# A short convolution of four taps: sixteen products with folded taps on TensorE instead of three projections with taps on VectorE

## The chip, the cores and the metric

One Trainium2 chip, one NeuronCore. The metric is device time in microseconds (us) of one execution of the whole program. The chip's engines run in parallel, each with its own queue in program order: TensorE (PE, matrix products), VectorE (DVE), ScalarE (ACT), GpSimd (POOL), and SyncE (SP), whose queue issues most of the transfers (DMA).

## What is computed

Four layers run one after another on an activation of 8 batches x 512 tokens x 128 channels, held in SBUF as channels x tokens: softmax attention, local attention with a gated feed-forward, a gated delta rule, and a feed-forward with integer weights. Each layer has a layer norm ahead of it and one behind it. The change is in the third. Cut to what matters there, with `x` the normed input of one batch:

```
def short_conv(x, w):                      # w: (128, 4)
    xp = jnp.pad(x, ((0, 0), (3, 0), (0, 0)))
    y = sum((xp[:, t:t + l, :] * w[:, t] for t in range(4)))
    return y * jax.nn.sigmoid(y)
q = short_conv(x @ Wq, conv_q)
k = short_conv(x @ Wk, conv_k)
v = short_conv(x @ Wv, conv_v)
beta, gamma = sigmoid(x @ Wb), sigmoid(x @ Wgamma)
o = delta_rule_chunkwise(l2norm(rotary(q)), l2norm(rotary(k)), v, beta, gamma, chunk=32)
return rmsnorm(o) @ Wo + sigmoid(x @ gate_w + gate_b) * rmsnorm(fractal_mixer(x))
```

Inside the delta rule every chunk of 32 tokens needs a triangular inverse, and a state of 32 x 32 for each head goes from chunk to chunk, 16 chunks one after another.

## The kernel before

The third and fourth layers are one function, `delta_block`, written as a pipeline over the 8 batches. Time is cut into slots. Batch b does a piece of work that is due at slot r in the program's slot 16 b + r, so a period of 16 slots passes between two batches, and some five batches are in the pipeline at once. Each engine has its own loop over the slots (`for n in SLOTS`), and within a slot the order in which the pieces are written. A piece waits on semaphores for its inputs and for its buffers, and everything behind it on its engine waits too. What sets the order around the change is therefore two things: the slot numbers, and the order of the lines inside one slot. There is no other planner.

The stages of one batch, with their slots before the change:

- Layer norm ahead of the layer (slots 0 to 4): `centre` (one product with the centring matrix), `centred` on ACT (copy and square), `variance` (four products of one column), `see_variance` and a chain of eleven small VectorE instructions for the inverse root (`roots`) in slot 1, `spread` (four products that spread the root over the rows) and `normal_x` in slot 4, which writes the normed batch `xp`.
- The short convolution (slots 5 to 15): `project` makes three products of 512 columns (L1662), one each for q, k and v, in two PSUM banks; `newest_tap` on ACT copies each to `acc` with the newest tap as its scale (L1975); `older_taps` on VectorE adds the three older taps, three instructions for each projection, nine in all (L2241); `turn_tile` transposes `acc` by TensorE into tokens x channels, three transposes (L1671) and a product of nine columns for the gates (L1672) for each of four tiles of 128 tokens, in slots 10, 11, 13 and 14 (`TILE_SLOT`). One slot after each of them come `sigmoids` on ACT and `gate` on VectorE (L2254), which writes the tile of q, k and v.
- The fractal mixer on VectorE (`mixer`, L2226 and L2229) in slot 10.
- Rotation and norms (slots 16 to 21): `turn_by_cos`, `rotate` on POOL (slot 16, for batch 1 slot 11), `add_half`, `add_base`, `squares`, `norms`, `weights`, `turn_k`, `turn_q`.
- Products inside the chunks (`grams`, slot 21; `make_a`, slot 22), the triangular elimination on POOL (slots 25 to 35) with a transfer through DRAM ahead of it and one behind it, `values`, `by_w`, `add_in` (slots 39 to 41), with `make_qp` and `make_mt` on VectorE.
- The scan (slots 42 to 48): fourteen steps, two in each slot. A step is four small products (L1765) and one VectorE instruction that writes the next state (`step`, L2333), each waiting for the other.
- Outputs (`outputs_within`, L1775, slot 49; `outputs_before`, slot 50), their norm, the output projection and the norm behind the layer (`make_y`, slot 55), and from slot 59 on the fourth layer: `d_centre` (L1852), `d_variance` (L1858), its `roots`, `d_spread`, three pairs of `d_gate` and `d_up` (L1876, L1885), `d_down` (L1891), and the same norm once more.

The VectorE part of the convolution that goes away:

```
for k in range(1, TAPS):
    ins = dve.scalar_tensor_tensor(out=acc[:, j, k:S], in0=ps[:, C0 + j % 2, 0:S - k],
                                   scalar=w.conv[:, j, TAPS - 1 - k:TAPS - k], in1=acc[:, j, k:S], ...)
```

## Time and profile before

| | before |
|---|---|
| three runs | 2071.3, 2079.08 and 2083.05 us; the middle one is the median |
| the profiled execution | 2074.18 us, with a span of 2072.2 us between its first and last instruction |
| busy share of the span | PE 81%, VectorE 68%, ACT 47%, POOL 37% |
| mean granted TensorE clock | 0.852 of full speed |

A row of a busy view gives, for a stretch of time, how long each engine was busy and with how many instructions; "PEclk" is the share of full speed that TensorE's clock was granted, 1.00 for 2.4 GHz and 0.50 for 1.2 GHz. A product of 32-bit numbers stands in the trace as two instructions, each with its own load of weights. The chain of waits follows the work that ended last back from its end: each piece on it is what the next piece waited for. The delta pipeline is the stretch from 1397 us to the end.

### The profile page before, as it was taken

The numbers are of one execution on the slowest core, as the hardware profiler recorded it, in microseconds if no ns is written. First come the engines' busy times: TensorE is split into PE (matmuls) and PEld (weight loads), VectorE is DVE, ScalarE is ACT, GpSimd is POOL, SyncE is SP. The second block draws the span as 40 slices with busy tenths as digits, with TensorE's granted clock in tenths as the row PEclk, the third lists the DMA queues.
The fourth block names the chain that finished last, engine by engine and source line by source line (L and its number), as shares of the span: only waits on it lengthen the run. The fifth ranks groups of instructions, "written<-read, shape, count | busy, mean of one in ns | idle before, by whom it ended". The sixth has DMA issues, their size and how long they took to land. (4 is left out here: it accounts for less than half of the span.)

```text
span 2072.2 us, 43715 instructions
## 1 busy us (share of the span) xinstructions
PE 1686.5 (81%) x17498; PEld 922.3 (45%) x17498; DVE 1400.6 (68%) x2818; ACT 964.6 (47%) x1664; POOL 765.1 (37%) x896
## 2 busy tenths in 40 slices
PE   4789999988678999999999999855568787887665
PEld 2222222222335555555555555533355555655442
DVE  3787787771388788878888887526656766675343
ACT  1377777786135566666666665512122222222111
POOL 2111111100155555555455555201765435444400
PEclk9999999998589999999999999975556675677666
DMA  6222222200012111111111111001010110011000
GB/s 196 63 62 63 63 63 62 63 2 1 11 24 47 29 29 34 29 29 29 34 30 44 37 24 24 11 1 44 21 32 17 33 27 17 22 33 28 17 7 10
DMA packets 89592, 73.25 MB, mean 35 GB/s; under 512 B 59696, under 2 KB 76208, under 8 KB 88368
## 3 DMA queue, kind: packets, MB, share of 16 engines
q1 hardware_dynamic: 87088, 66.27, 13.9%
q10 hardware_dynamic: 2304, 4.20, 0.6%
q8 instruction: 140, 2.29, 0.5%
q14 instruction: 60, 0.49, 0.1%
HBM read 28.11 MB, written 18.87 MB: 23 GB/s over the span
## 5 line engine op out<-in xcount | busy, mean ns | idle before, releaser
L662 DVE TENSOR_REDUCE a_negm<-ps 128x2 f32<-128x1024 f32 x256 | 310.2, 1224 | 97.7 <-PE ps L263 93.2
L489 ACT ACTIVATE a_prob<-ps 128x512 f32<-128x512 f32 x512 | 279.3, 600 | 110.1 <-PE ps L283 106.5
L1263 POOL TENSOR_TENSOR b_prob<-b_prob,b_rden 128x1024 f32<-128x1024 f32 x64 | 121.4, 1897 | 252.1 <-DVE b_rden L1346 252.1
L263 PE MATMUL ps<-a_kst,a_qst 48*128 48x512 bf16 x512 | 164.7, 421 | 28.2 <-DMA a_kst<-a_spill 16.2
L1256 POOL TENSOR_TENSOR b_rot<-b_rot,b_swap 128x1024 f32<-128x1024 f32 x64 | 150.7, 2355 | 92.0 <-DVE b_swap L1316 92.0
L283 PE MATMUL ps<-a_qst,a_kst 51*128 51x512 bf16 x512 | 167.9, 401 | 13.6 <-ACT a_prob L489 9.6
L307 PE MATMUL ps<-a_prob,a_va 128*32 128x512 f32 x1024 | 144.1, 636 | 1.7
L1309 DVE TENSOR_TENSOR b_rot<-ps,b_direct 128x512 f32<-128x512 f32 x128 | 87.9, 686 | 82.6 <-ACT b_sq L1122 81.9
L1250 POOL TENSOR_TENSOR b_rot<-b_rot,b_root 128x1024 f32<-128x1024 f32 x64 | 121.9, 1904 | 53.1 <-DVE b_root_t L1294 53.1
L2180 POOL TENSOR_TENSOR c_rank<-c_own_a,c_own_u 128x126 f32<-128x126 f32 (+22 forms) x248 | 99.7, 402 | 81.6 <-DMA c_own_a<-c_a_rows 63.9
L868 PE MATMUL ps<-b_wqkv,b_h_in 128*128 128x512 f32 x256 | 126.6, 619 | 1.6 <-ACT b_v L1133 1.6
L1167 ACT ACTIVATE b_pT<-ps 128x1024 f32<-128x1024 f32 x64 | 65.5, 1024 | 121.6 <-PE ps L919 121.6
L283 PEld LDWEIGHTS ps<-a_qst,a_kst 51*128 51x128 bf16 x512 | 34.5, 94 | 188.6 <-ACT a_prob L489 166.4
L615 POOL CAST a_mx<-a_negm 128x32 bf16<-128x32 f32 x16 | 3.4, 211 | 303.5 <-DVE a_negm L662 303.5
L2182 POOL TENSOR_TENSOR c_own_u<-c_own_u,c_rank 128x126 f32<-128x126 f32 (+22 forms) x248 | 100.6, 406 | 19.4
L1122 ACT ACTIVATE b_sq<-ps 128x512 f32<-128x512 f32 x128 | 76.6, 600 | 59.6 <-PE ps L868 58.4
L1316 DVE TENSOR_TENSOR b_swap<-ps,b_swap 128x256 f32<-128x256 f32 x256 | 95.5, 415 | 0.0
L2333 DVE TENSOR_TENSOR c_state<-ps,c_N 128x32 f32<-128x32 f32 x112 | 21.2, 189 | 98.4 <-PE ps L1765 98.2
L1140 ACT ACTIVATE b_prob<-b_prob 128x1024 f32<-128x1024 f32 x64 | 67.7, 1057 | 42.9 <-DVE b_prob L1335 42.7
L1332 DVE TENSOR_REDUCE b_low<-ps 128x8 f32<-128x1024 f32 x64 | 77.8, 1216 | 3.9 <-PE ps L904 3.8
L1342 DVE TENSOR_REDUCE b_den<-b_prob 128x8 f32<-128x1024 f32 x64 | 77.6, 1212 | 3.9 <-ACT b_prob L1140 3.9
L1335 DVE TENSOR_TENSOR b_prob<-ps,b_low 128x1024 f32<-128x1024 f32 x64 | 78.4, 1224 | 2.2
(323 smaller groups left out, 3822.3 us busy)
## 6 DMA issues: line engine op xcount, KB each, us to landing
b_past<-b_v SPq DMA_DIRECT2D x16, 512.0 KB, 4.3
a_spill<-a_parts SPq DMA_DIRECT2D x48, 128.0 KB, 2.4
a_qst<-a_spill SPq DMA_DIRECT2D x32, 192.0 KB, 3.6
a_kst<-a_spill SPq DMA_DIRECT2D x32, 192.0 KB, 4.4
b_past<-b_v SPq DMA_DIRECT2D x16, 384.0 KB, 5.8
c_own_a<-c_a_rows SPq DMA_DIRECT2D x16, 256.0 KB, 4.0
a_spill<-a_parts SPq DMA_DIRECT2D x16, 192.0 KB, 2.9
a_spill<-a_parts SPq DMA_DIRECT2D x48, 64.0 KB, 2.1
```

The costliest lines, as they stand in the source:

```text
L263: return pe.matmul(ps[:, SC + 2 * (i % 2) + a, :], qst[stack, b % 2, p, tile(qt)], kst[stack, b % 2, p, :], start=True, stop=True)
L283: up(s.e_ready, pe.matmul(ps[:, EX + a, :], kst[stack, b % 2, p, tile(kt)], qst[stack, b % 2, p, :], start=True, stop=True))
L307: last = pe.matmul(ps[32 * j:32 * j + 32, OUT, :], va[:, b % 3, kt, 4 * g + j, :], prob[:, q % 3, j, :], start=kt == 0, stop=kt == NT - 1)
L489: act.activation(prob[:, q % 3, 2 * (i % 2) + a, :], ps[:, EX + a, :], ACT.Exp).then_inc(s.exp_done.sem, 1)
L662: up(s.maxed, dve.tensor_reduce(negm[:, b % 2, u % NT, :, u // NT], ps[:, lo:lo + 2, :], AX.X, ALU.max, negate=True))
L868: up(s.qk_ready, pe.matmul(ps[:, QK + i, :], h_in[:, j % 2, tile(t)], w[:, i * INNER:(i + 1) * INNER], start=True, stop=True))
L1250: up(s.scaled, pool.tensor_tensor(part, part, by.unsqueeze(2).to_broadcast([P, 2 * H1, HD1]), ALU.mult))
L1256: up(s.added, pool.tensor_tensor(rot[:, n % RING, :], rot[:, n % RING, :], swap[:], ALU.add))
L1263: up(s.weighted, pool.tensor_tensor(part, part, rden[:, n % 2, :].unsqueeze(2).to_broadcast([P, H1, P]), ALU.mult))
L1316: up(s.product, dve.tensor_tensor(dst[:, :, to], src[:, :, fro], w.tab_swap[:, t, i, to].unsqueeze(1).to_broadcast([P, H1, 32]), ALU.mult))
L2180: link(pool, s.ranked, pool.tensor_tensor(part, own_a[:, j, 0:j].unsqueeze(2).to_broadcast([P, j, n]), own_u[:, j, lo:].unsqueeze(1).to_br ...
L2182: up(s.added, pool.tensor_tensor(own_u[:, 0:j, lo:], own_u[:, 0:j, lo:], part, ALU.add))
```

## The change

The convolution's taps are folded into the weights once: `make_taps` on VectorE multiplies the three projections' weights by each tap's row (four instructions, once in the program), and a tap becomes one product of 128 tokens by 384 columns (393 for the newest tap, which carries the gates), with a slice of `xp` that is shifted by the tap's age as the stationary operand. Four taps add up in one PSUM bank for each tile of 128 tokens, so a batch has sixteen such products, one in each of the slots 5 to 20. They come out as tokens x channels. `project`, `newest_tap`, `older_taps`, `turn_tile` and the buffer `acc` go away. `sigmoids` and `gate` stand in slots 9, 13, 17 and 21. Everything behind the convolution is due six slots later, `rotate` in slot 22 for every batch, and the program has 193 slots in place of 188. Some pieces move on their own: `mixer` from slot 10 to 5, the layer norm's `roots` from slot 1 to 3, `mean_gamma` from 24 to 23, `copy_g` from 25 to 24, `square_frac` and the fractal variance from 14 and 15 to 9 and 11. The taps' table is loaded to all 128 partitions (128 x 1536 numbers in place of 128 x 12).

```diff
-    SLOTS = range(PERIOD * (B - 1) + 76)
+    SLOTS = range(PERIOD * (B - 1) + 81)
-    tile_bank = lambda t: C0 + 1 - t % 2
-    TILE_SLOT = (10, 11, 13, 14)
-    gate_slot = lambda b, c: 63 + c
+    gate_slot = lambda b, c: 69 + c
-            def project(b, j):
...
-                up(s.projected, pe.matmul(ps[:, C0 + j % 2, :], w.w3[:, j * P:(j + 1) * P], xp[:, b % 2, PAD:],
-                                          start=True, stop=True))
-            def turn_tile(b, t):
...
-                for j in range(3):
-                    pe.transpose(ps[:, tile_bank(t), j * P:(j + 1) * P], acc[:, j, tile(t)], m.ident[:])
-                up(s.conv, pe.matmul(ps[:, tile_bank(t), 3 * P:GATED], xp[:, b % 2, PAD + t * P:PAD + t * P + P],
-                                     w.gates[:], start=True, stop=True))
+            def tap(b, i):
+                t, k = divmod(i, TAPS)
+                xn = xp[:, b % 2, PAD - k + t * P:PAD - k + t * P + P]
+                if k == 0:
+                    if i == 0:
+                        after(pe, s.ready_taps, 1)
+                        after(pe, s.xn_done, b + 1)
+                    u = NT * b + t
+                    if u >= 2:
+                        after(pe, s.sigm, 3 * (u - 1))
+                        after(pe, s.gated, u - 1)
+                cols = GATED if k == 0 else 3 * P
+                last = pe.matmul(ps[:, C0 + t % 2, 0:cols], xn, w.taps[:, TAPS - 1 - k, 0:cols], start=k == 0,
+                                 stop=k == TAPS - 1)
+                if k == TAPS - 1:
+                    up(s.conv, last)
-                for j in range(3):
-                    for b in due(n, (5, 6, 8)[j]):
-                        project(b, j)
-                for t in range(NT):
-                    for b in due(n, TILE_SLOT[t]):
-                        turn_tile(b, t)
+                for i in range(NT * TAPS):
+                    for b in due(n, 5 + i):
+                        tap(b, i)
-            def newest_tap(b, j):
...
-                act.activation(acc[:, j, :], ps[:, C0 + j % 2, :], ACT.Copy,
-                               scale=w.conv[:, j, TAPS - 1:TAPS]).then_inc(s.first.sem, 1)
-                for b in due_by(n, lambda b: 11 if b == 1 else 16):
+                for b in due(n, 22):
                     rotate(b)
+            def make_taps():
+                dve.wait_ge(m.loaded_taps, 16 * len(w.first_loads))
+                for k in range(TAPS):
+                    up(s.setup if k < TAPS - 1 else s.ready_taps,
+                       dve.tensor_tensor(w.taps[:, k, 0:3 * P], w.w3[:], w.conv[:, k, :], ALU.mult))
                 for b in due(n, 1):
                     see_variance(b)
+                for b in due(n, 3):
                     roots(va, ra, ta, s.root_ln)
+                    if b == 0:
+                        make_taps()
-                for b in due(n, 10):
+                for b in due(n, 5):
                     mixer(b)
-                for j in range(3):
-                    for b in due(n, (6, 7, 9)[j]):
-                        older_taps(b, j)
                 for t in range(NT):
-                    for b in due(n, TILE_SLOT[t] + 1):
+                    for b in due(n, 9 + TAPS * t):
                         gate(b, t)
-    w.first_loads = [(w.w3[:], ins["c_w3"]), (w.conv[:], ins["c_conv"]), (w.gates[:], ins["c_gates"])]
+    w.first_loads = [(w.conv[:], ins["c_conv"].partition_broadcast(P)), (w.w3[:], ins["c_w3"]),
+                     (w.taps[:, TAPS - 1, 3 * P:GATED], ins["c_gates"])]
```

All other numbers of slots behind the convolution grow by six (for example `grams` 21 to 27, the scan 42 to 48, `d_centre` 59 to 65).

On TensorE, the scan of a batch in mid-program before the change. L1765 are the scan's products, L1671 and L1672 a later batch's tile, L1833, L1852 and L1858 pieces of an earlier batch's end:

```order
L1833 MATMUL ps<-ident,c_yn 128x128 x4
L1765 MATMUL ps<-c_state,c_MT 32x32 x8
L1671 MATMUL ps<-ident,c_acc 128x128 x3
L1672 MATMUL ps<-c_w_gates,c_xp 128x9
L1852 MATMUL ps<-x,centre 128x512
L1765 MATMUL ps<-c_state,c_MT 32x32 x8
L1858 MATMUL ps<-mean_col,ln_both 128x1 x4
```

The same place now. L1758 are the scan's products, L1663 the taps, L1635 the variance of a new batch's layer norm; L1826, L1845 and L1851 are the L1833, L1852 and L1858 of above:

```order
L1826 MATMUL ps<-ident,c_yn 128x128 x4
L1758 MATMUL ps<-c_state,c_MT 32x32 x4
L1635 MATMUL ps<-mean_col,ln_both 128x1 x4
L1758 MATMUL ps<-c_state,c_MT 32x32 x4
L1663 MATMUL ps<-c_w_taps,c_xp 128x393
L1845 MATMUL ps<-x,centre 128x512
L1758 MATMUL ps<-c_state,c_MT 32x32 x8
L1663 MATMUL ps<-c_w_taps,c_xp 128x384
L1851 MATMUL ps<-mean_col,ln_both 128x1 x4
```

Before, the new batch's norm stood behind the scan, and four of the scan's seven slots held a tile; now the norm stands between the scan's steps, and a tap stands in each of the seven.

On VectorE, the scan's state writes (L2333) before the change. L2226 and L2229 are the mixer, L2241 the taps:

```order
L2241 SCALAR_TENSOR_TENSOR c_acc<-ps,c_w_conv,c_acc 128x511
L2241 SCALAR_TENSOR_TENSOR c_acc<-ps,c_w_conv,c_acc 128x510
L2241 SCALAR_TENSOR_TENSOR c_acc<-ps,c_w_conv,c_acc 128x509
L2333 TENSOR_TENSOR c_state<-ps,c_N 128x32
L2226 TENSOR_SCALAR c_frac<-c_xp,c_w_frac_own 128x512
L2229 SCALAR_TENSOR_TENSOR c_frac<-c_xp,c_w_frac_w,c_frac 128x512 x4
L2333 TENSOR_TENSOR c_state<-ps,c_N 128x32
L2368 TENSOR_TENSOR x<-x,ps 128x512
```

And now, where L2298 are the state writes, L2187 the last instruction of a chain of roots, L2198 writes `xp`, L2204 and L2207 are the mixer:

```order
L2187 SCALAR_TENSOR_TENSOR c_ra<-c_ta,c_ra 128x4
L2298 TENSOR_TENSOR c_state<-ps,c_N 128x32 x2
L2198 TENSOR_TENSOR c_xp<-ln_both,ps 128x512
L2298 TENSOR_TENSOR c_state<-ps,c_N 128x32 x2
L2372 TENSOR_TENSOR c_d_xn<-ln_both,ps 128x512
L2204 TENSOR_SCALAR c_frac<-c_xp,c_w_frac_own 128x512
L2207 SCALAR_TENSOR_TENSOR c_frac<-c_xp,c_w_frac_w,c_frac 128x512 x4
L2298 TENSOR_TENSOR c_state<-ps,c_N 128x32
L2219 TENSOR_TENSOR c_tok<-ps,c_sg 128x3x128
```

The taps are gone from it. The chain of roots of the layer norm, which stood behind the scan, now stands directly behind the chain of roots of the fourth layer, with both between two state writes.

## Rows read from the trace of the kernel before

**Rows 1.** The page: TensorE's busy tenths and granted clock, 40 slices of the span.

```profile
PE   4789999988678999999999999855568787887665
...
PEclk9999999998589999999999999975556675677666
```

**Rows 2.** Windows: stretch, length, busy us of PE, PEld, DVE, ACT, POOL; PEclk; DMA share, GB/s.

```profile
1672.00:1674.00 2.00, 2.00 (x12) 0.64 (x11) 1.53 (x4) 0.86 (x2) 1.84 (x4) 0.82 0.00 0
1675.00:1740.00 65.00, 51.35 (x995) 38.15 (x995) 44.97 (x139) 16.98 (x41) 27.59 (x65) 0.67 0.13 27
1682.00:1684.00 2.00, 0.11 (x1) 0.11 (x1) 1.82 (x2) 0.72 (x1) 0.00 (x0) 0.74 0.88 86
1692.00:1694.00 2.00, 2.00 (x4) 0.72 (x3) 1.73 (x9) 0.00 (x0) 0.00 (x0) 0.70 0.00 0
1706.00:1708.00 2.00, 1.60 (x84) 1.32 (x72) 1.90 (x5) 0.00 (x0) 1.61 (x6) 0.71 0.03 8
```

**Rows 3.** Line L2254 (gate) in five windows: ns min/median/max, first and last start.

```profile
L2254 DVE TENSOR_TENSOR c_tok<-ps,c_sg x4: 548/550/557, 1425.2 to 1429.8; 128x384 f32<-128x384 f32 x4
L2254 DVE TENSOR_TENSOR c_tok<-ps,c_sg x3: 548/548/548, 1526.1 to 1533.1; 128x384 f32<-128x384 f32 x3
L2254 DVE TENSOR_TENSOR c_tok<-ps,c_sg x1: 548/548/548, 1738.8 to 1738.8; 128x384 f32<-128x384 f32 x1
L2254 DVE TENSOR_TENSOR c_tok<-ps,c_sg x1: 548/548/548, 1810.6 to 1810.6; 128x384 f32<-128x384 f32 x1
L2254 DVE TENSOR_TENSOR c_tok<-ps,c_sg x2: 548/548/548, 1876.3 to 1881.9; 128x384 f32<-128x384 f32 x2
```

**Rows 4.** Groups by line, delta pipeline: busy us, mean ns | idle before, releasers.

```profile
L2241 DVE SCALAR_TENSOR_TENSOR c_acc<-ps,c_w_conv,c_acc 128x511 f32<-128x511 f32 (+2 forms) x72 | 53.6, 747 | 8.6 <-ACT c_acc L1975 6.6
L1975 ACT ACTIVATE c_acc<-ps,c_w_conv 128x512 f32<-128x512 f32 x24 | 16.5, 687 | 63.6 <-PE ps L1662 63.5
L1662 PE MATMUL ps<-c_xp,c_w_w 128*128 128x512 f32 x48 | 38.8, 915 | 8.3 <-DVE c_acc L2241 7.4 <-DVE c_xp L2220 0.9
L1671 PE MATMUL ps<-ident,c_acc 128*128 128x128 f32 x96 | 28.7, 437 | 8.9 <-DVE c_acc L2241 4.8 <-DVE c_tok L2254 4.1
```

**Rows 5.** Chain of waits, 1652 to 1724.5 us: shares by line, then start, us, piece.

```profile
by line: issue 7.5%; PE ps L1852 5.3%; PE ps L1891 5.2%; DVE c_acc L2241 4.4%; DVE c_frac L2229 4.3%; PE ps L1858 3.7%; PE ps L1765 3.1%; PE ps L1876 2.6%; PE ps L1662 2.6%; PE ps L1644 2.6%; PE ps L1671 2.6%; PE ps L1800 2.5%; PE ps L1632
...
1655.37 1.87 PE ps L1858 x8
...
1667.48 1.92 PE ps L1876 x2
...
1697.86 0.86 PE ps L1852 x2
...
1701.36 0.80 PE ps L1858 x8
```

**Rows 6.** The same chain: the marks of one period, and pieces between them.

```profile
1676.01 1.29 PE ps L1775 x82
...
1678.31 0.17 DVE c_va L2214
...
1680.76 1.24 DVE c_qk L2273
...
1717.37 0.18 DVE c_state L2333
1717.56 0.41 DVE c_frac L2226
...
1721.21 0.10 DVE c_state L2333
```

**Rows 7.** Chain of waits of the whole pipeline: the next period's first mark.

```profile
1747.43 1.29 PE ps L1775 x82
```

**Rows 8.** VectorE's timeline, the first batch: start, us, instruction [idle before, releaser].

```profile
1407.61 0.69 DVE L2220 TENSOR_TENSOR c_xp<-ln_both,ps 128x512 f32<-128x512 f32 x1 [2.29 <-PE ps L1644]
```

**Rows 9.** DMA issues, 1385 to 1425 us: KB, median us from issue to landing.

```profile
c_w_eye_u<-in_c_eye_u SPq DMA_DIRECT2D x1, 256.0 KB, 2.7
```

More of the change, by code:

```diff
@@ L2090, in _ @@
                     act.activation(w.mix[:], w.rot[:], ACT.Sigmoid).then_inc(s.ready_act.sem, 1)
-                for b in due(n, 60):
+                for b in due(n, 66):
                     d_centred(b, 0)
@@ L2101, in _ @@
                     d_store(b)
-                for b in due(n, 38):
+                for b in due(n, 44):
                     copy_tt(b)
-                for b in due(n, 39):
+                for b in due(n, 45):
                     copy_uw(b)
-                for b in due(n, 41):
+                for b in due(n, 47):
                     copy_n(b)
@@ L2186, in _ @@
                 for k in range(31):
-                    for b in due(n, 25 + k // 3):
+                    for b in due(n, 31 + k // 3):
                         if k == 0:
@@ L2234, in see_frac @@
                 up(s.f_seen, dve.tensor_scalar(vb[:, 32:36], ps[:, F0, 0:NT], 1.0, 1e-5, ALU.mult, ALU.add))
-            def older_taps(b, j):
-                if b == 0 and j == 0:
-                    dve.wait_ge(m.loaded_taps, 16 * len(w.first_loads))
-                after(dve, s.first, 3 * b + j + 1)
-                for k in range(1, TAPS):
-                    ins = dve.scalar_tensor_tensor(out=acc[:, j, k:S], in0=ps[:, C0 + j % 2, 0:S - k],
-                                                   scalar=w.conv[:, j, TAPS - 1 - k:TAPS - k], in1=acc[:, j, k:S],
-                                                   op0=ALU.mult, op1=ALU.add)
-                    if k < TAPS - 1:
-                        link(dve, s.dve, ins)
-                    else:
-                        up(s.tapped, ins)
             def gate(b, t):
@@ L2425, in _ @@
                 for k in range(7):
-                    for b in due(n, 42 + k):
+                    for b in due(n, 48 + k):
                         step(b, 2 * k + 1)
-                for i, slot in enumerate((lambda b: 61, lambda b: down_slot(b) + 3)):
+                for i, slot in enumerate((lambda b: 67, lambda b: down_slot(b) + 3)):
                     for b in due_by(n, slot):
@@ L2440, in _ @@
                     d_finish(b)
-                for b in due(n, 22):
+                for b in due(n, 28):
                     make_a(b)
                     make_att(b)
-                for b in due(n, 40):
+                for b in due(n, 46):
                     make_qp(b)
```

128 lines of the change are left out of this document (54 added, 74 removed).

## The prediction

> **What bounds the kernel now.** I read the page's slices first. Up to the 27th of 40, TensorE is busy nine tenths and its clock is granted in full; behind that, in the delta pipeline, busy drops to five to eight tenths and the clock to 0.5 to 0.7 [rows 1]. The change touches nothing else, so the sum is made there. In mid-pipeline, 65 us hold 51.4 us of TensorE, 45.0 us of VectorE, 17.0 us of ACT and 27.6 us of POOL, at a mean clock of 0.67 [rows 2]. No engine is full: a period is a path that goes back and forth between engines. The end of one batch's last `gate` to the next one's is 71.8 and 71.3 us late in the pipeline (1738.8, 1810.6, 1881.9) [rows 3]; I use 71.4. From the last gate of the last batch to the end there are 190 us, in which no work of the convolution is left.
>
> The chain of waits cuts a period at three marks: `outputs_within` at 1676.0, the end of the second norm's column products at 1701.4 + 0.8 = 1702.2, the scan's first state write at 1717.4, and `outputs_within` again at 1747.4 [rows 5 to 7]. So the scan stage (I) takes 30.0 us, the outputs and products (II) 26.2, the chunk values and VectorE's norms (III) 15.2: 71.4 together. The clock changes inside: it drops near 1706 and 1682, it rises near 1672 and 1693 [rows 2]. A wide product of 512 columns takes 1.92 us at 1.2 GHz and 0.86 at 2.4 GHz, four one-column products 1.87 and 0.80 [rows 5]. Stage I is nearly all at 1.2 GHz.
>
> **What goes away, for each batch.** VectorE: nine tap instructions, 53.6 / 8 = 6.7 us. ACT: three copies, 16.5 / 8 = 2.1 us, no part of the path by itself. TensorE: three projections, 38.8 / 8 = 4.9 us, twelve transposes, 28.7 / 8 = 3.6 us, and four small gate products [rows 4]. On the path of 72.5 us stand 4.4% of taps, 2.6% of projections and 2.6% of transposes [rows 5]: 3.2 + 1.9 + 1.9 = 7.0 us.
>
> **What is added.** Sixteen products of 384 columns. By the wide product, a tap is 384/512 x 1.92 = 1.44 us at 1.2 GHz and 0.65 at 2.4 GHz: 23 or 10 us for each batch, against some 9 us that leave. TensorE's load grows by 1 to 14 us in a period that leaves it about 15 us idle. So the place of each tap decides. In slots 3, 8, 9, 10, 13, 14 and 15 TensorE waits for something else (a chain of roots, a gate's multiplication, the outputs' norm, ACT's copy of the chunk values), and a tap is hidden there; the one in slot 5 runs beside the mixer. If one of these waits were shorter its tap would cost its 0.65 to 1.44 us. Slots 0, 1, 2, 4, 6, 7, 11 and 12 put it on the path.
>
> **What is moved.** The layer norm and mixer of a new batch, which stood behind the scan, now stand inside it.
>
> Stage I, piece by piece at 1.2 GHz. Slots 0 and 1 on TensorE: centring 1.92, tap 1.44, transposes of y about 1.1 (some four of L1671's), column products 1.87, tap 1.44, second centring 1.92, scan products about 1.2: 10.9 us. Slot 2: tap, column products and two scan steps, 1.44 + 1.87 + 0.5 = 3.8. Slot 3: two chains of roots on VectorE, one behind the other, each 1680.76 - 1678.31 = 2.45 us [rows 6], between two state writes: 5.1 with a write. Slot 4: two spreads, each as wide as a wide product, a tap and two scan products: 1.9 + 1.44 + 1.9 + 0.7 = 5.9. Slot 5: the norm's multiplication 0.7, the mixer 1721.21 - 1717.56 = 3.65 [rows 6], two state writes: 5.0. From the last `gate` to `outputs_within`: gate 0.55, two state writes, two multiplications of the fourth layer, and the wait for its second gate, 4.3. Sum 35.0, 5.0 more than the 30.0 of before.
>
> Stage II: the projections leave (-1.9); the norm's column products and roots leave for stage I (-0.8 - 2.45); the stretch at low clock from 1682 to 1693 should go, because the long root chain no longer delays the multiplication for which TensorE sat idle, and I put half of four us of TensorE there (-2.0, an estimate; 0 if it stays). In come three taps at full clock (+2.0) and two sets of one-column products that change slots (+1.6). Together -3.6.
>
> Stage III: the taps leave (-3.2), but the product behind them was partly beside them and comes out: I take back a quarter. -2.4.
>
> The sum of three stages is 5.0 - 3.6 - 2.4 = -1.0. Stage I was built from pieces without gaps, and the chain of before has 7.5% of "issue", time that no wait explains [rows 5]: 0.075 x 35.0 = +2.6. So a period grows by 1.6 us, with bounds of -1.0 (no gaps) and +6 (below).
>
> The first and last batch: the norm of batch b+1 now comes ahead of the last gate of batch b. That is some 9 us more before the first batches leave and 9 us less in the last period, which has no new norm: 0, with bounds of -6 and +8, as the clock in those stretches can be at either level. Behind the last gate both programs hold the same work for 60 slots, so the five extra slots cost nothing by themselves. At the start, the folding is four instructions of 384 columns, as `gate` has, 4 x 0.55 = 2.2 us [rows 3], in the 2.29 us in which VectorE waits for the first spread [rows 8]: nothing. It waits for the bigger table, 786 KB; by the 256 KB that landed in 2.7 us [rows 9] that is up to 8 us from the pipeline's start, where the first root chain takes as long. 0, at most 3.
>
> **The sum.** Six periods x 1.6 = 10 us: 2074.2 + 10 = 2084 against the profiled execution. The median of the runs is 4.9 us above that execution, so I put the forecast at 2089.
>
> The step on which this hangs most is the clock. The rows show rises behind several wide products in a row and drops behind small ones and idle time [rows 2]. The Trainium skill (TensorE: Matmul & The Clock Gate, Part 1) says that throttled is the default state and that activity releases it; by that rule alone sixteen more wide products would lift the clock, and the time would be that of the first rival. The trace agrees with the direction, not with the amount: TensorE was busy 79% of the period at a mean clock of only 0.67.
>
> **The rivals.** (1) *The clock stays high through the scan*: a tap in every slot keeps TensorE from falling back. For it: no slot is left without a wide product. Against: the 5 us of roots in slot 3 leave TensorE idle for three, and idle time is what stood ahead of the drop near 1682 too. At 2.4 GHz, slots 0 to 2 and 4 lose about half of their TensorE time, 9 us; I take 6, because the clock must rise first. A period then changes by 1.6 - 6 = -4.4, six by -26: 2048, by the median 2053. It decides once the clock falls back no more than once in a period, at the roots. Faster.
> (2) *TensorE becomes the bound at low clock*: with hardly a gap left for 1.2 GHz, the stretch near 1682 stays low (+2.0) and three hidden taps surface (3 x 0.79 = +2.4): 6.0 for a period, 36 in all: 2110, by the median 2115. For it: its load grows by up to 14 us. Against: a fuller TensorE is what comes before a rise in the rows.
> (3) *It cancels*: the gaps of stage I are no more than in my pieces. -1.0 x 6 = -6: 2068, by the median 2073. No change.
>
> **How the numbers follow.** Forecast 0.42, rival (1) 0.20, rival (2) 0.20, rival (3) 0.18. A measurement of this kernel can tell about 0.5% (10 us) from no change, so no change is 2069 to 2089. The forecast lies at the edge of it: of its 0.42 I put 0.16 into no change and 0.26 into slower; with (2) that is 0.46 slower. Rival (3) gives 0.14 to no change and 0.04 to faster, (1) 0.18 to faster and 0.02 to no change: 0.22 faster, 0.32 the same. The range goes from 2050, just under rival (1), to 2126, rival (2) with the 8 us bound of the start and the 3 us of the table; about 0.2 lies outside. The likeliest case alone is 2076 to 2102.
>
> **What would show it.** The profile after should show no L2241, 128 products of 384 or 393 columns with 1.4 or 0.65 us each, VectorE some 54 us less busy in all, TensorE more. Gate to gate, a late period should be 71 to 75 us; a stage I near 37, a II near 23, a III near 13. If the granted clock late in the pipeline is above 0.8, rival (1) is the case; below 0.65 with TensorE over 90% busy, rival (2). I am wrong in the mechanism if stage I is no longer than before, or if periods shrink without a rise of the clock.

## The result, and the profile after

| | before | after |
|---|---|---|
| median of 16 runs each | 2074.31 us (2069.36 to 2083.05) | 2085.99 us (2074.51 to 2094.95) |
| the profiled execution, its span | 2074.18 us, 2072.2 us | 2085.30 us, 2083.3 us |
| VectorE's busy share | 68% | 65% |
| mean granted TensorE clock | 0.852 | 0.875 |

The changed kernel is slower: its ratio to the kernel before is 1.0055, with a 95% interval of 1.004 to 1.0071, some 11 us. TensorE's clock went up, VectorE has less to do, and still nothing was won.

The page's slices of the changed kernel, TensorE's busy tenths and granted clock (before: [rows 1]):

```profile
PE   4789999988678999999999999856487887777664
...
PEclk9799999998589999999999999976657888788666
```

Behind the 27th slice the clock stands at 0.6 to 0.8 for most of the pipeline, where it was 0.5 to 0.7. To see what a period makes of that I cut one at the prediction's three marks. First the kernel before: the outputs and products (II), the chunk values (III), the scan stage (I), and a whole period (columns as in [rows 2]):

```profile
1676.00:1702.20 26.20, 22.00 (x452) 15.07 (x456) 19.16 (x59) 8.44 (x16) 5.41 (x12) 0.80 0.23 35
1702.20:1717.40 15.20, 11.69 (x410) 9.68 (x406) 13.89 (x45) 3.34 (x8) 6.66 (x19) 0.65 0.13 38
1717.40:1747.40 30.00, 24.08 (x164) 15.27 (x164) 14.81 (x43) 7.64 (x22) 21.76 (x40) 0.55 0.02 8
1747.40:1819.20 71.80, 57.90 (x1022) 40.08 (x1024) 47.86 (x144) 19.43 (x45) 33.63 (x70) 0.67 0.12 24
```

The changed kernel in the same order:

```profile
1689.80:1713.60 23.80, 21.20 (x452) 14.98 (x452) 15.80 (x44) 8.36 (x19) 10.04 (x18) 0.92 0.22 35
1713.60:1729.70 16.10, 10.44 (x408) 7.76 (x408) 10.65 (x40) 3.81 (x10) 9.69 (x26) 0.84 0.19 52
1729.70:1760.70 31.00, 23.38 (x166) 13.73 (x166) 16.48 (x52) 5.30 (x13) 14.14 (x27) 0.81 0.01 2
1760.70:1832.60 71.90, 54.49 (x1028) 35.82 (x1031) 42.35 (x135) 17.47 (x42) 33.97 (x70) 0.83 0.11 24
```

A period holds 3.4 us less of TensorE (54.5 against 57.9), although sixteen products came in, because the clock is 0.83 and not 0.67. It holds 5.5 us less of VectorE. The older taps, projections and transposes of [rows 4] are gone from the groups of lines, and the taps stand there instead, 141.5 us for eight batches of sixteen, 1.1 us each:

```profile
L1663 PE MATMUL ps<-c_w_taps,c_xp 128*128 128x384 f32 (+1 forms) x256 | 141.5, 659 | 4.9 <-issue 2.0 <-DVE c_tok L2219 1.6 <-DVE c_xp L2198 1.2
```

A period lasts as long as before, 71.9 us. So some nine us of work left the two busiest engines and turned into waiting. The view of TensorE's waits shows where: line, what it waited for, us in the whole pipeline, times, the longest. The changed kernel:

```profile
PE ps L1758 <- DVE c_state L2298: 41.7, 54, 3.7
PE ps L1682 <- DVE c_qk L2244: 30.7, 2, 23.8
PE ps L1734 <- DVE c_MT L2292: 25.4, 8, 5.0
PE ps L1690 <- DVE c_on L2310: 15.4, 6, 4.2
```

The same waits before:

```profile
PE ps L1765 <- DVE c_state L2333: 43.3, 65, 3.0
PE ps L1689 <- DVE c_qk L2279: 18.7, 3, 7.3
...
PE ps L1697 <- DVE c_on L2345: 7.0, 6, 4.2
...
PE ps L1741 <- DVE c_MT L2327: 5.9, 5, 2.0
```

The wait for `make_mt` (c_MT) went from 5.9 to 25.4 us. The one for c_qk, 23.8 us at its longest, is a single stop in the first batches. On VectorE, by the groups of lines (busy us, mean ns | idle before, releaser), `add_half` (L2238), the gate (L2219) and `turn_by_cos` (L2231) of the changed kernel read:

```profile
L2238 DVE TENSOR_TENSOR c_qk<-c_qk,c_part_b 128x1024 f32<-128x1024 f32 x8 | 19.0, 2377 | 22.6 <-POOL c_part_b L2123 22.6
...
L2219 DVE TENSOR_TENSOR c_tok<-ps,c_sg 128x384 f32<-128x384 f32 x32 | 17.6, 552 | 27.3 <-ACT c_bg L1968 27.3
...
L2231 DVE TENSOR_TENSOR c_qk<-c_tok,c_w_cos 128x1024 f32<-128x1024 f32 x8 | 14.1, 1761 | 0.1
```

And before (the gate L2254, `turn_by_cos` L2266, `add_half` L2273):

```profile
L2254 DVE TENSOR_TENSOR c_tok<-ps,c_sg 128x384 f32<-128x384 f32 x32 | 17.4, 550 | 6.1 <-ACT c_bg L1986 6.1
...
L2266 DVE TENSOR_TENSOR c_qk<-c_tok,c_w_cos 128x1024 f32<-128x1024 f32 x8 | 10.0, 1251 | 0.1
...
L2273 DVE TENSOR_TENSOR c_qk<-c_qk,c_part_b 128x1024 f32<-128x1024 f32 x8 | 9.8, 1226 | 0.2
```

The gate's wait for ACT's sigmoids (c_bg) went from 6.1 to 27.3 us. It and the wait for `make_mt` belong together, as VectorE's and TensorE's timeline of the changed kernel shows (start, us, instruction, in brackets the idle time before it and what ended it):

```profile
1787.81 1.73 PE L1734 MATMUL ps<-c_qk,c_uw 32*32 32x64 f32 x128 [0.35 <-ACT c_uw L2008]
...
1788.46 0.56 DVE L2219 TENSOR_TENSOR c_tok<-ps,c_sg 128x384 f32<-128x384 f32 x1 [1.39 <-ACT c_bg L1968]
1788.93 0.68 DVE L2318 TENSOR_TENSOR c_y<-c_y,ps 128x512 f32<-128x512 f32 x1
...
1794.48 0.20 DVE L2328 SCALAR_TENSOR_TENSOR c_shift<-c_mean_var,c_ry 128x4 f32<-128x4 f32 x1
1794.60 0.67 DVE L2286 TENSOR_TENSOR c_qp<-c_kq,ps 128x512 f32<-128x512 f32 x1
...
1795.19 0.68 DVE L2292 TENSOR_TENSOR c_MT<-c_eye_g,ps 128x512 f32<-128x512 f32 x1
...
1796.29 0.94 PE L1734 MATMUL ps<-c_uw,c_qk 32*32 32x32 f32 x62 [5.02 <-DVE c_MT L2292]
```

The gate of a tile stands in slot 13, ahead of `make_y` (L2318 to L2328, nearly six us with its chain of roots), and `make_y` stands ahead of `make_qp` and `make_mt` (L2286, L2292). The gate waits 1.39 us for the sigmoids, which stand behind two copies of the chunk values on ACT; `make_y` follows it; and TensorE stands still for 5.02 us. Measured from the stage's first mark, `make_mt` ends 11.2 us behind it in each of the late periods, where it was 11.7 before: the 2.3 us of taps that left VectorE here came back as the gate and its wait, 1.39 + 0.56.

The rest of stage III lies behind `make_mt`. In the late periods the first state write came 3.5 to 3.8 us behind it before, and comes 4.8 to 5.9 us behind it now. Before, the second half of the chunk values (L1741) is followed by the scan's first products (L1765):

```profile
1714.05 1.74 PE L1741 MATMUL ps<-c_uw,c_qk 32*32 32x32 f32 x128 [0.63 <-DVE c_MT L2327]
1716.48 0.33 PE L1765 MATMUL ps<-c_N,c_MT 32*32 32x32 f32 x8 [0.69 <-ACT c_N L2032]
```

Now a tap (L1663) stands between them:

```profile
1725.05 1.92 PE L1734 MATMUL ps<-c_uw,c_qk 32*32 32x32 f32 x128 [4.78 <-DVE c_MT L2292]
1726.90 1.65 PE L1663 MATMUL ps<-c_w_taps,c_xp 128*128 128x384 f32 x2
1728.48 0.33 PE L1758 MATMUL ps<-c_N,c_MT 32*32 32x32 f32 x6
```

ACT's copy that the scan waits for ended at 1727.61, and the scan began 0.87 us behind it. In the kernel that leaves this tap out (below) the whole stretch from `make_mt` to the first state write is 3.0 us in the late periods.

A second place is the end of the scan stage. The timeline of the changed kernel again, with POOL's rotation (L2123, L2126):

```profile
1756.45 2.54 POOL L2123 TENSOR_TENSOR c_part_b<-c_tok,c_w_sin 128x512 f32<-128x512 f32 x2 [15.05 <-DVE c_tok L2219]
...
1757.87 2.20 DVE L2231 TENSOR_TENSOR c_qk<-c_tok,c_w_cos 128x1024 f32<-128x1024 f32 x1
...
1758.95 3.33 POOL L2126 TENSOR_TENSOR c_base<-c_tok,c_w_share 128x1024 f32<-128x1024 f32 x1
1759.99 0.68 DVE L2382 TENSOR_TENSOR c_d_gt<-c_d_sg,ps 128x512 f32<-128x512 f32 x1
...
1760.72 1.29 PE L1768 MATMUL ps<-c_uw,c_qk 32*32 32x32 f32 x128 [1.36 <-DVE c_d_gt L2382]
...
1761.38 1.99 DVE L2238 TENSOR_TENSOR c_qk<-c_qk,c_part_b 128x1024 f32<-128x1024 f32 x1
```

And before:

```profile
1739.39 2.54 POOL L2145 TENSOR_TENSOR c_part_b<-c_tok,c_w_sin 128x512 f32<-128x512 f32 x2 [5.57 <-DVE c_tok L2254]
...
1741.89 2.34 POOL L2148 TENSOR_TENSOR c_base<-c_tok,c_w_share 128x1024 f32<-128x1024 f32 x1
...
1745.00 1.23 DVE L2266 TENSOR_TENSOR c_qk<-c_tok,c_w_cos 128x1024 f32<-128x1024 f32 x1
```

POOL's rotation begins with the last gate and takes 4.8 us when `turn_by_cos` does not run beside it. Before, the next batch's centring and two wide products of the fourth layer stood on TensorE between the last state writes, `turn_by_cos` came 6.2 us behind the gate (1738.76 to 1745.00), and it took 1.23 us. Now it comes 2.05 us behind it (1755.82 to 1757.87), both run at once, `turn_by_cos` takes 2.20 us, and `outputs_within` waits for the multiplication behind it (L2382).

The total has a third part. The changed kernel's pipeline began at 1401.7 us, the other's at 1397.8; the layers ahead are the same, and over the fourteen profiles of this study they end anywhere from 1391.6 to 1404.1 us. So I measure from the pipeline's own start. The first outputs come 147.6 us behind it (before: 138.1), the fifth batch's 283.3 us later (283.3), the last batch's 182.1 us after that (184.6), and the end 68.6 us later (68.4). In this execution the whole loss behind the pipeline's start, 9.5 us, lies in the first batches; steady periods are even; the last batches give back 2.5. Of the 9.5 us, 4.5 are there at the first state write (125.1 us behind the start, before 120.6), and 5.0 arise in the first scan, in which a new batch's norm now stands (22.5 us to the first outputs, before 17.5).

### The profile page after: what moved, and what is told of

It is laid out like the page before. It is cut to its first block and busy times, and to the rows that moved or that the text cites. A ratio compares the mean times of both kernels' runs of the same rounds, so it can differ in the third digit from the quotient of the medians.

```text
span 2083.3 us, 43715 instructions
## 1 busy us (share of the span) xinstructions
PE 1707.2 (82%) x17546; PEld 914.4 (44%) x17546; DVE 1354.0 (65%) x2750; ACT 947.8 (45%) x1640; POOL 761.3 (37%) x896
## 5 line engine op out<-in xcount | busy, mean ns | idle before, releaser
L1663 PE MATMUL ps<-c_w_taps,c_xp 128*128 128x384 f32 (+1 forms) x256 | 141.5, 659 | 4.9 <-issue 2.0
L2158 POOL TENSOR_TENSOR c_rank<-c_own_a,c_own_u 128x126 f32<-128x126 f32 (+22 forms) x248 | 96.5, 389 | 87.5 <-DMA c_own_a<-c_a_rows 69.9
L1167 ACT ACTIVATE b_pT<-ps 128x1024 f32<-128x1024 f32 x64 | 65.5, 1024 | 122.4 <-PE ps L919 122.4
L2160 POOL TENSOR_TENSOR c_own_u<-c_own_u,c_rank 128x126 f32<-128x126 f32 (+22 forms) x248 | 99.5, 401 | 19.4
L2298 DVE TENSOR_TENSOR c_state<-ps,c_N 128x32 f32<-128x32 f32 x112 | 21.2, 190 | 111.2 <-PE ps L1758 110.4
L1140 ACT ACTIVATE b_prob<-b_prob 128x1024 f32<-128x1024 f32 x64 | 67.6, 1057 | 42.5 <-DVE b_prob L1335 42.3
```

Of the source, the lines that this page charges most:

```text
L1663: last = pe.matmul(ps[:, C0 + t % 2, 0:cols], xn, w.taps[:, TAPS - 1 - k, 0:cols], start=k == 0, stop=k == TAPS - 1)
L2158: link(pool, s.ranked, pool.tensor_tensor(part, own_a[:, j, 0:j].unsqueeze(2).to_broadcast([P, j, n]), own_u[:, j, lo:].unsqueeze(1).to_br ...
L2160: up(s.added, pool.tensor_tensor(own_u[:, 0:j, lo:], own_u[:, 0:j, lo:], part, ALU.add))
```

## Experiments

The table has all twelve runs of the study beside the changed kernel and the kernel before. "First outputs" are counted from the pipeline's start, "period" is the mean of the three from the second to the fifth batch's `outputs_within`, both of one profiled execution; the last column is TensorE's wait for `make_mt` in the whole pipeline.

| | ratio to before, 95% interval | first outputs, us | period, us | wait for c_MT, us |
|---|---|---|---|---|
| before | 1 | 138.1 | 71.2 | 5.9 |
| the changed kernel | 1.0055 (1.004 to 1.0071) | 147.6 | 71.5 | 25.4 |
| the same again | one run, 2092.0 us | 153.4 | 71.9 | 25.8 |
| one tap of four | 0.9991 (0.9974 to 1.0007) | 141.0 | 69.6 | 27.2 |
| every tap twice | 1.007 (1.0049 to 1.0091) | 150.4 | 73.2 | 24.4 |
| later slots alone | 1.0134 (1.0109 to 1.0158) | 156.0 | 76.0 | 6.2 |
| taps in pairs, old slots | 1.0045 (1.0024 to 1.0066) | 141.9 | 72.6 | 24.2 |
| pairs, early rotation | 1.0023 (1.0006 to 1.0039) | 142.5 | 72.4 | 23.9 |
| early rotation | 1.0061 (1.0043 to 1.0078) | 145.8 | 72.0 | 25.1 |
| `turn_by_cos` later | 1.0037 (1.002 to 1.0053) | 153.4 | 72.1 | 25.7 |
| roots back | 1.0038 (1.0025 to 1.0051) | 149.9 | 70.0 | 25.1 |
| mixer back | 1.0031 (1.0018 to 1.0044) | 140.9 | 70.9 | 22.4 |
| `turn_by_cos`, roots, mixer together | 0.9997 (0.998 to 1.0015) | 144.6 | 69.6 | 26.4 |
| and `make_y` later | 0.9961 (0.9941 to 0.9981) | 145.5 | 68.3 | 0.3 |

The two profiles of the changed kernel differ by 5.8 us in the first outputs (147.6 and 153.4), so a difference of that size between two rows is not shown to come of an edit. Their waits for `make_mt` differ by 0.4 us.

**Leaving taps out.** Only slots 8, 12, 16 and 20 keep a product:

```diff
-                for i in range(NT * TAPS):
-                    for b in due(n, 5 + i):
-                        tap(b, i)
+                for t in range(NT):
+                    for b in due(n, 8 + TAPS * t):
+                        tap(b, TAPS * t)
```

> The changed kernel with one product in place of four for each tile: the three older taps are left out of the computation, the newest stands in the slot of the oldest, so that every gate waits as long as before. TensorE loses 12 products for each batch, some 12 x 1.1 = 13 us. Theory A (the clock pays): the taps cost a steady period nothing, because they keep TensorE's clock up; without three quarters of them the granted clock of a steady period falls from 0.84 towards 0.7, a period stays at 71 to 72 us, and the time is 2078 to 2092. Theory B (the taps are on the path): half of the 13 us goes from each of seven periods, so a period is 64 to 66 us and the time is near 2040.

It ran in 2073.38 us. A late period is 68.3 us; its row and that of its scan stage:

```profile
1719.10:1750.40 31.30, 21.95 (x156) 12.84 (x156) 16.95 (x52) 6.40 (x16) 16.24 (x32) 0.66 0.03 10
1750.40:1818.70 68.30, 49.09 (x1000) 33.73 (x1000) 42.48 (x135) 17.50 (x42) 34.00 (x70) 0.75 0.12 25
```

Neither theory holds alone. The clock fell as the first said (0.83 to 0.75 in the period, 0.66 in the scan stage), and the time fell by 12.6 us, where the first had room for 8 and the second wanted 46. Some 100 us of TensorE's work in eight batches (by the 1.1 us of a tap) are worth 13 us of time. One part of it is the tap between the chunk values and the scan: without it the first state write of the late periods came 3.0 us behind `make_mt`, in place of 4.8 to 5.9.

**Doubling them.** In `tap`, ahead of the product:

```diff
+                if k == 0:
+                    pe.matmul(ps[:, C0 + t % 2, 0:cols], xn, w.taps[:, TAPS - 1 - k, 0:cols], start=True, stop=True)
+                else:
+                    pe.matmul(ps[:, C0 + t % 2, 0:cols], xn, w.taps[:, TAPS - 1 - k, 0:cols], start=False, stop=False)
                 last = pe.matmul(...
```

> The changed kernel with every tap's product made twice (the older taps then count double in the sum, the newest is overwritten by itself): 16 more wide products for each batch, some 10 us at 2.4 GHz. Leaving twelve out gave 3.4 us for a late period, at a clock of 0.75 in place of 0.84. Theory A (TensorE's stops hide a part and the clock pays another): a period grows by 4 to 6 us at a granted clock of 0.9, seven of them 28 to 42: 2114 to 2128. Theory B (the stops are used up): each product shows in full, 10 us for a period, near 2160. Theory C (TensorE still has room): 2086 to 2100.

It ran in 2090.43 us: theory C. Two scan stages and a period:

```profile
1738.80:1771.10 32.30, 26.69 (x184) 15.59 (x186) 16.35 (x52) 5.30 (x13) 11.80 (x22) 0.87 0.01 1
1811.60:1840.70 29.10, 23.26 (x184) 13.53 (x187) 16.57 (x52) 5.30 (x13) 13.76 (x26) 0.99 0.00 1
1771.10:1840.70 69.60, 59.41 (x1060) 38.72 (x1063) 42.63 (x135) 17.69 (x42) 34.44 (x70) 0.95 0.12 25
```

With sixteen more products the period shown lasts 69.6 us at a clock of 0.95 and the neighbouring one 75.1; the mean of three is 73.2, where the changed kernel's two profiles have 71.5 and 71.9. So most of the added work did not lengthen the period, and by the intervals of the two ratios the whole time can't be told from the changed kernel's. The Trainium skill (TensorE: Matmul & The Clock Gate, Part 1) says that activity releases the throttle; by the late periods shown (0.75, 0.83 and 0.95 with 4, 16 and 32 products for a batch) the runs agree.

**The later slots alone.** The old convolution where it was, all numbers from slot 16 on raised by six:

```diff
-                    for b in due(n, 42 + k):
+                    for b in due(n, 48 + k):
                         scan(b, 2 * k + 1)
-                for b in due(n, 21):
+                for b in due(n, 27):
                     grams(b)
...
```

> The kernel before with its old convolution, but with everything behind the convolution six slots later, as the change has it. Theory A (the later slots cost the first batches): the norm of one more batch stands inside the first batch's scan, the first outputs come 7 to 10 us later, the last period gives some 6 us back, steady periods are as they were: 2077 to 2084. Theory B (the shift costs nothing, the taps do): 2071 to 2077, like before. A third case: the old convolution collides with the scan in its new place and each period grows by 1 us or more: above 2084.

2104.31 us, the third case: the first outputs came 17.9 us later than before the change, and periods are 74.0 to 78.4 us. The run does not separate the shift from the collision of the old convolution with the scan; it shows that the changed kernel, with taps and its other moves behind the same shift, is 16 us (by the ratios) to 18 us (by the medians) cheaper.

**The shift taken back.** Two taps in each of slots 5 to 12, everything behind them in its old slot:

```diff
-                    for b in due(n, 5 + i):
+                    for b in due(n, 5 + i // 2):
                         tap(b, i)
-                    for b in due(n, 9 + TAPS * t):
+                    for b in due(n, 7 + 2 * t):
                         gate(b, t)
```

> The changed kernel with two taps in each of slots 5 to 12, gates in slots 7, 9, 11 and 13, and everything behind the convolution in its old slots (the six slots taken back; 188 slots). Theory A (the later slots cost the first batches, the taps cost nothing): the first outputs come some 9 us earlier than in the changed kernel, periods stay 71 to 72 us: 2074 to 2079. Theory B (the taps cost wherever they stand): 2083 to 2090. If the taps in pairs stand on the path of the outputs and products, where the old projections and transposes stood, a period grows by up to 16 x 0.7 - 7.0 = 4 us: 2090 to 2105.

2086.10 us: theory B by its number, but not by its reason. The first outputs came 5.7 us earlier than in the changed kernel, where theory A had nine; the period from the second to the third batch then took 76.8 us and gave it back. The first scan took 16.5 us (19.4 in the other kernel with pairs, below), but the first state write came 125.4 us behind the pipeline's start, as in the changed kernel (125.1). So the later slots can account for the 5.0 us in the first scan or for a part of them, but not for the 4.5 ahead of it, which stay open. The second stage grew to 28.0 us; pairs of taps and the mixer stand there now.

**Batch 1's rotation early**, in the changed kernel (and, with slots 11 and 16, in the one with pairs):

```diff
-                for b in due(n, 22):
+                for b in due_by(n, lambda b: 17 if b == 1 else 22):
                     rotate(b)
```

> The changed kernel with batch 1's rotation on POOL in its slot 17 in place of 22, as the kernel before has it earlier too (slot 11 in place of 16). In the changed kernel it stands behind 21 elimination steps of batch 0, and VectorE stands still for 18.9 us behind it (1476.7 to 1495.6). Theory A (this wait is part of the loss of the first batches): the wait goes, the first outputs come 2 to 6 us earlier, 2080 to 2084. Theory B (the first scan is set by POOL's elimination, which holds the same rotation in either order): first outputs within 1 us, 2085 to 2089.

And for the one with pairs:

> Taps in pairs in the old slots (as in the run with pairs), and batch 1's rotation in slot 11, as the kernel before has it. With pairs alone the first outputs came 141.9 us behind the pipeline's start, 3.8 us later than before the change, and the second period was 76.8 us. Theory A (the late rotation of batch 1 is what is left of the loss of the first batches there): first outputs at 138 us or earlier and a second period near 71, 2077 to 2082. Theory B (it is not): 2084 to 2089. If steady periods gain as well from the removed VectorE work, below 2072.

In the changed kernel the wait of 18.9 us shrank to 3.3 and nothing came of it: 2089.43 us, first outputs 1.8 us earlier, nearer to theory B. TensorE's single stop for c_qk went from 23.8 to 9.0 us with it, and a stop of 18.1 us for ACT's copy c_TT stood there in its place, so removing that stop alone did not bring the first outputs forward. With pairs the time fell to 2079.70 us, as theory A had it, but the first outputs were no earlier (142.5 us) and the second period was 73.8. The intervals of the two kernels with pairs overlap (1.0023 and 1.0045), so the gain itself is not shown.

**Three pieces put elsewhere, one by one.** The roots and the mixer go back to their old slots; `turn_by_cos`, which the change had only shifted with the rest, goes behind the multiplication that it delays:

```diff
-                for b in due(n, 22):
-                    turn_by_cos(b)
                 for b in due(n, 23):
+                    turn_by_cos(b)
                     add_half(b)
```

> The changed kernel with the rotation's first multiplication on VectorE (turn_by_cos) in slot 23 in place of 22, behind the fourth layer's multiplication that outputs_within waits for. In the changed kernel it runs beside POOL's rotation, takes 2.20 us in place of 1.23 and delays outputs_within by as much. Theory A (this collision takes up the gain of the clock): a period is 1 to 2 us shorter, seven of them 7 to 14: 2072 to 2079. Theory B (another wait takes its place: what is moved behind outputs_within delays the next thing by as much): within 3 us of the changed kernel, 2083 to 2089.

The chain of roots:

```diff
                 for b in due(n, 1):
                     see_variance(b)
+                    roots(va, ra, ta, s.root_ln)
...
-                for b in due(n, 3):
-                    roots(va, ra, ta, s.root_ln)
```

> The changed kernel with the layer norm's chain of roots back in slot 1 in place of 3. In the changed kernel two chains stand back to back between two state writes (1740.55 to 1745.0) and TensorE stands idle for 3.65 us; the clock falls there. Theory A (the double stop costs the scan its clock): the scan stage is 1 to 2 us shorter at a higher clock, 2074 to 2081. Theory B (a chain holds the scan up by its 2.3 us wherever it stands in it): within 3 us, 2083 to 2089.

The mixer (and its square from slot 9 to 14, its variance from 11 to 15). With the scan six slots later, slot 10 now lies behind the scan, where before the change it was the scan's first slot:

```diff
-                for b in due(n, 5):
+                for b in due(n, 10):
                     mixer(b)
```

> The changed kernel with the mixer back in slot 10 in place of 5, its square in 14 and its variance in 15 (as before the change). The mixer's 3.6 us leave the scan stage, where the trace of the changed kernel shows it on the chain of waits, for the stretch between the outputs and the next scan, where VectorE has some 12 us idle in 41. Theory A (the scan stage is bound by VectorE's pieces between state writes): scan stage 2 to 3.5 us shorter, the rest up to 2 us longer, a period 70, 2074 to 2081. Theory B (the mixer holds up the multiplications and norms of the outputs as much as it held up the scan): 2083 to 2090.

They gave 2082.92, 2082.62 and 2081.32 us, each between its two theories, and each with an interval that overlaps the changed kernel's: alone, none is shown to gain. In the first, `turn_by_cos` costs 11.1 us in place of 14.1:

```profile
L2231 DVE TENSOR_TENSOR c_qk<-c_tok,c_w_cos 128x1024 f32<-128x1024 f32 x8 | 11.1, 1389 | 0.1
```

With the mixer back, the first outputs came 6.6 us earlier, and a scan stage is 27.8 or 32.6 us long, by the clock it gets:

```profile
1721.10:1753.70 32.60, 27.00 (x170) 15.62 (x172) 13.29 (x47) 5.30 (x13) 16.47 (x30) 0.65 0.00 1
1793.90:1821.70 27.80, 20.78 (x169) 12.14 (x169) 13.90 (x47) 5.25 (x13) 17.65 (x32) 0.85 0.00 1
```

**The same kernel again.**

> The changed kernel once more, unchanged, for a second profile. In the first its pipeline began 4.0 us later than in the kernel before, and its late periods were 71.7, 70.9 and 71.8 us, scan stages 31.0 and 30.8. Theory A (the late start was chance; periods come in two kinds, by whether the clock rises in the scan stage): the pipeline begins at 1394 to 1398 us, and one or two of the late periods are 74 us or more, with a scan stage at 0.60 to 0.65. Theory B (all of it belongs to the change): a start at 1400 or later, and late periods of 71 to 72 us.

2092.0 us, mixed. The pipeline began late again (1401.1 us), for which I have no reason. Its own length was 688.9 us against 681.6 in the first profile, and the late periods were 71.6, 74.3 and 69.9 us, two kinds as theory A said:

```profile
1735.50:1770.40 34.90, 28.16 (x167) 16.42 (x167) 16.30 (x52) 5.30 (x13) 14.59 (x28) 0.63 0.01 2
1811.00:1840.30 29.30, 22.83 (x166) 12.82 (x166) 16.73 (x52) 5.25 (x13) 13.61 (x25) 0.80 0.00 1
```

One program, two scan stages: 34.9 us at a clock of 0.63 and 29.3 at 0.80. In the kernel before, those of the second to the sixth batch all are 29.5 to 30.1 us at 0.50 to 0.57.

**All three together.** The edits above in one kernel.

> The changed kernel with three of its moves taken back together: the chain of roots in slot 1, the mixer in slot 10 with its square in 14 and variance in 15, and turn_by_cos in slot 23 behind the multiplication that outputs_within waits for. One by one they gave 0.17%, 0.24% and 0.18% of the time. Theory A (they are separate stops of the scan stage): the sum, 0.6%: 2072 to 2077, no slower than the kernel before, with the scan stage of a late period at 27 us or less. Theory B (each only moves the places at which TensorE's clock falls): one of them is as good as all three, 2079 to 2084, with periods of two kinds as in the single runs, scan stages of 28 to 30 us at a granted clock of 0.75 or more and of 33 to 35 at 0.60 to 0.65.

2072.64 us, by the time theory A, the sum, and no different from the kernel before. TensorE's waits for the state's writes fell from 41.7 to 29.7 us. The scan stages, 27.7 to 30.4 us, did not get to the 27 that theory A had, and the periods were 68.3, 68.9 and 71.7 us. The loss in the first batches is not what was undone: the first outputs still came 6.5 us later than before the change, and the periods, at a mean of 69.6 us, paid for it. The wait for `make_mt` is left, in the group of line L1734:

```profile
L1734 PE MATMUL ps<-c_uw,c_qk 32*32 32x32 f32 x1024 | 14.3, 231 | 32.8 <-DVE c_MT L2292 26.4 <-issue 6.4
```

**And `make_y` behind `make_mt`.**

```diff
-                for b in due(n, 61):
+                for b in due(n, 62):
                     make_y(b)
```

> The kernel with the three moves taken back, and one move more: VectorE's norm of y (make_y) in slot 62 in place of 61, that is behind make_qp and make_mt of the next batch in place of ahead of them. In the kernel with the three moves taken back (2072.6 us), TensorE stands idle for 4.84 us ahead of by_w's second half (1776.0 to 1780.9), waiting for make_mt, which stands behind the gate and the six us of make_y. Theory A (that wait is where the removed VectorE work went): the idle time falls below 2 us, the first state write comes 2 to 4.5 us earlier in a period, a period is 65 to 67 us, and the time 2043 to 2060, faster than both kernels. Theory B (make_y now stands between make_mt and the first state write, on the same engine, and holds that up in its turn): the idle time moves there, a period stays 68 to 70, and the time is 2067 to 2078.

The wait is gone from the same group, and a late period is 68.3 us:

```profile
L1734 PE MATMUL ps<-c_uw,c_qk 32*32 32x32 f32 x1024 | 14.0, 217 | 8.6 <-issue 8.2 <-DVE c_MT L2292 0.3
```

Its windows from `outputs_within` to the first state write, and of the scan stage behind it:

```profile
1688.40:1726.30 37.90, 31.08 (x858) 22.72 (x858) 29.66 (x89) 12.13 (x29) 15.46 (x35) 0.90 0.20 38
1726.30:1756.80 30.50, 27.93 (x166) 16.40 (x166) 11.83 (x48) 5.52 (x14) 18.74 (x36) 0.62 0.03 10
```

2068.28 us, 0.9961 of the kernel before (0.9941 to 0.9981): faster than both kernels. The mechanism is that of theory A, the time that of theory B. The stretch from `outputs_within` to the first state write is 37.9 us where it was 40.2 to 42.5 without this edit, so some 3 us were won. But the scan stage behind it went to 30.5 us at a clock of 0.62 in every one of the four periods, where three of four were near 28 us at 0.75 without the edit, and that took much of it back.

## Why the prediction was right, and where it was not

The time came out (2089, measured 2086.0), and the sign, though 0.55% stands only just outside of what counts as no change. That was luck: the sum's terms were off in both directions. The loss was to come from six periods, which hardly changed, and came from the first batches, which were put at 0; and 4.9 us of the 2089 were the distance from the profiled execution to a median of three runs, which with sixteen runs is 0.1 us (2074.31 and 2074.18).

- **"The step on which this hangs most is the clock."** The time did hang on it, and I misjudged it. I built the scan stage from pieces at 1.2 GHz, 35.0 us, plus 2.6 for gaps. Measured: 31.0 and 30.8 us in one execution, 34.9 and 29.3 in the other. Where the clock stays at 0.63 the 35.0 is met; where it reaches 0.8 it is five less. Of what I called moved into the scan only the norm is new there: the mixer already stood between its first two state writes (1717.56 to 1721.21). So the clock half of rival (1) came true, a mean of 0.83, and the time half did not: the period stayed at 71.9. By the prediction's own sign ("above 0.8, rival (1) is the case") rival (1) would have been read off this trace, and 2053 us with it; that sign failed.
- **Stage II, -3.6:** measured -2.4 (23.8 us). The low stretch after the long root chain did go: the stage's clock is 0.92, not 0.80.
- **Stage III, -2.4:** this step failed. The stage grew by 0.9 us here (16.1 against 15.2) and to 17.2 a period later. The taps left VectorE as I had said, but I did not ask what is late next there: the gate, now ahead of `make_y`, waits for ACT, and `make_mt` stands behind both, so that it ends only 0.5 us earlier behind the mark (11.2 against 11.7). And the tap of slot 15, which I had called hidden, holds up the scan's first products by 0.9 us; with stops of up to 2.0 us ahead of it, the stretch behind `make_mt` grew from 3.5 to between 4.8 and 5.9 us. The last experiment shows that TensorE's wait for `make_mt` was real, and that 3 of its 5 us could be had back.
- **A period +1.6, six of them +10:** measured 0 for four periods in one execution and 2.5 in the other. Stage I came out 6.6 us shorter than forecast, II and III together 4.5 to 5.7 longer, and the errors met.
- **The first and last batch, 0 with bounds of -6 and +8:** the mis-sized term. The first outputs came 9.5 and 15.3 us later, as "some 9 us more" had it or worse, though only 5.0 and 6.9 of it in the first scan, where the norm now stands; the period in which the last norm is missing gave back 5.5 us (65.7 against 71.2), of nine expected, and the stretch between the last two batches' outputs took 57.9 us against 54.0 in exchange. Net +6.9 and +12.0. Why the last batch lost is open: no work of the convolution is left there, and the kernels with later slots alone and with one tap of four show 54.2 and 54.4.
- **Setup 0, at most 3:** right. The bigger table landed 4.0 us behind the pipeline's start, the folding ran from 7.6 to 9.6 us, and the first batch's `xp` began at 9.8 us, as before.
- **A tap 0.65 or 1.44 us:** right; single ones in the chain of waits took 0.65 (1781.47) and 1.44 (1800.04).
- **Not foreseen:** `turn_by_cos` and POOL's rotation now run at once. I took 4.3 us from the last gate to `outputs_within`; it is 4.9. Undoing this together with the moves of the roots and the mixer is worth 0.58% of the time (1.0055 to 0.9997); each alone is about as large as its uncertainty, so how the 0.58% is shared among the three is not shown.

So the change's 11 us can be had back without touching its products, by putting three pieces elsewhere, and with a fourth it gains. The products are not free (without twelve of the sixteen it is 13 us less), but sixteen more cost some 4, which is within the uncertainty. Taking the shift of six slots back, with the taps in pairs, gained nothing by itself. Which edit would win back the 9.5 us of the first batches is not known.

## What to carry to other kernels

On engines that take their work in order, work taken off one engine can show up as a wait at the next instruction that something stands in front of; before counting a saving, look up what else stands in that queue between the freed place and the one others wait for. When a change moves a piece by a slot, list what will newly run beside it and what will newly stand ahead of it. Where a stage runs at either of two clocks, give its length for both and let the range hold both.

## What was new about the hardware

A multiplication of 128 x 1024 on VectorE with both inputs in SBUF seems not to share SBUF with a POOL multiplication but to wait for it: `turn_by_cos` began at 1757.87, POOL's product ended at 1758.99, and 1758.99 + 1.23 is 1760.2, close to its end at 1760.07. POOL's next product waited in its turn (3.33 us in place of 2.34, ending at 1762.28), and so did `add_half` (1.99 in place of 1.23). The multiplications that read PSUM took 0.68 us beside POOL and alone. The Trainium skill (SBUF — State Buffer, Who interferes with whom) says that two SBUF inputs on VectorE contend with a GpSimd instruction that reads SBUF, and that the second of them is blocked; the rows agree to 0.15 us.

Doubling the products of one kind (128 more in the program) cost 0.15% of the time, less than its uncertainty, with a higher clock in the periods shown; leaving 96 out gained 0.64%, with a lower one.

TensorE also stands still where the views name no wait, as for 2.00 us ahead of the tap at 1800.04. A transfer of the page's queue q8, which carries instructions, began at 1797.41, 2.6 us ahead of the end of that stop. The delta pipelines of the fourteen profiles have 95 such stops of more than 0.8 us, and each ends 2.2 to 3.0 us behind the start of such a transfer. They add up to 8.8 us in the kernel before, and to 12.4 and 14.7 in the two profiles of the changed one. That TensorE waits for its own instructions there is the reading at hand; no run here tests it.
